# A graph-network kernel: prologue, turns and tail reordered, lane one-hots laid out lane by lane

## What was changed

- Prologue: the window ranges are made ahead of the attributes' fields; the table keeps one packed word for each window (first tile, number of tiles times 256), and the running sum is kept in registers. The variance's epsilon is added on VectorE, not on GpSimd. W is folded with a_src and a_dst beforehand, so that one matmul per node tile gives Wh and s_d straight from hT; the row scores follow behind the first window. All weights are transposed here.
- Lane one-hots: `lane_hot` is stored lane by lane ([lane, tile]) and made in nine operations from 16-bit operands with steps of one; TensorE reads one tile of it with a stride of 162 elements.
- Turns: the cell offsets `cell_w` are made on VectorE, not on GpSimd; the reads of the ranges stand behind the weighing; a window's closing matmuls have 2 columns, not 320.
- Tail: degrees of tiles 2 to 9 move behind the first cell's gates; the last turns move behind the branch.

```diff
-        lane_hot = carve([ETP, P], BF16, 2)
+        lane_hot = carve([P, ETP], BF16, 2)
...
-        def edge_tiles(eng, j):
-            return (eng.value_load(table[0:1, 0, j:j + 1]),
-                    eng.value_load(table[0:1, 1, j:j + 1]),
-                    eng.value_load(table[0:1, 2, j:j + 1], min_val=0, max_val=SLOTS))
+        def edge_tiles(eng, j, ahead):
+            word = eng.value_load(table[0:1, j:j + 1], min_val=0, max_val=256 * (ETP + 1))
+            first, tiles = eng.snap(word & 255), eng.snap(word >> 8)
+            return (first, tiles, ahead), eng.snap(ahead + tiles)
...
 # GpSimd
-            def window_cells(j, half):
-                if later(j, 2):
-                    pool.wait_ge(K.window, j - 1)
-                g.tensor_tensor(cell_w[:, half], fields[:, 2],
-                                base_w[:, bass.ds(j, 1)].to_broadcast([P, ETP]), ALU.subtract).then_inc(K.cellw, 1)
...
             def norm_scale(r):
-                pool.wait_ge(S0.stats, r + 1)
-                g.tensor_tensor(var_e[:], mv[:, :, 1], eps[:], ALU.add).then_inc(S0.var, 1)
                 pool.wait_ge(S0.var, r + 1)
                 g.tensor_tensor(rstd[:], var_e[:], power[:], ALU.pow).then_inc(S0.rstd, 1)
...
 # ScalarE
-            for J in range(NT + 1):
-                turn(J)
-            weights(0)
-            weights(1)
-            degrees(0, 4)
-            turn(NT + 1)
-            weights(2)
-            weights(3)
-            degrees(4, 8)
-            turn(NT + 2)
-            degrees(8, 10)
+            turn(0)
+            act.wait_ge(S0.s_ps, 1)
+            a.activation(s_rows[:], smallf[:, 0:NP], ACT.Identity, bias=proj[:, 2:3]).then_inc(S0.s_rows, 1)
+            for J in range(1, NT + 2):
+                turn(J)
+            degrees(0, 2)
...
             with act.If(1 - flag):
+                turn(NT + 2)
                 first_cells(lambda: attn_out(NT - 1, NT - 1))
+            degrees(2, 6)
+            degrees(6, 10)
...
 # VectorE
+            def variances(r):
+                dve.wait_ge(S0.stats, r + 1)
+                v.tensor_scalar(var_e[:], mv[:, :, 1], EPS, None, ALU.add).then_inc(S0.var, 1)
...
+            def window_cells(j, half):
+                if j >= 2:
+                    dve.wait_ge(K.pair, ends[j - 2])
+                v.tensor_scalar(cell_w[:, half], fields[:, 2], -float(CELLS * j), None, ALU.add).then_inc(K.cellw, 1)
...
-            part = ETP // LANE_PARTS
-            for k in range(0, ETP, part):
-                v.tensor_tensor(lane_hot[:, k:k + part],
-                                iota[:, 0:P].unsqueeze(1).to_broadcast([P, part, P]),
-                                fields[:, 0, k:k + part].unsqueeze(2).to_broadcast([P, part, P]),
-                                ALU.is_equal).then_inc(S0.lanes, 1)
-                if k == 0:
-                    layernorm(0)
+            window_cells(0, 0)
+            window_cells(1, 1)
+            layernorm(0)
+
+            for k in range(0, ETP, LANE_PART):
+                last = v.tensor_tensor(lane_hot[:, :, k:k + LANE_PART],
+                                       lanes16[:, k:k + LANE_PART].unsqueeze(1).to_broadcast([P, P, LANE_PART]),
+                                       lane_no[:], ALU.is_equal)
+            last.then_inc(S0.lanes, 1)
...
                 if there(J - 1):
                     read_digits(J - 1)
-                for j in (2 * J + 1, 2 * J + 2):
-                    if j < NW:
-                        ranges[j] = edge_tiles(dve, j)
+                if there(J + 1):
+                    window_cells(2 * J + 2, 0)
                 if there(J - 2):
                     weigh(J - 2)
+                next_range(2 * J + 1)
+                next_range(2 * J + 2)
...
 # TensorE
-            for lo, hi in spans():
-                last = mm(smallf[:, lo:hi], wT[:, W_GAT], hT[:, lo:hi], start=True, stop=True)
-            last.then_inc(S0.WhT_ps, 1)
...
             for i in range(NT):
-                mm(psD[:, i:i + 1], WhT[:, i * P:(i + 1) * P], bcol[:, A_DST:A_DST + 1], start=True, stop=True,
-                   skip_group_check=True)
...
-            for i in range(NT):
-                last = t_.transpose(smallf[:, i * P:(i + 1) * P], WhT[:, i * P:(i + 1) * P], ident[:])
-            last.then_inc(S0.Wh_T, 1)
+                o = small[:, i // 3, i % 3 * (P + 1):(i % 3 + 1) * (P + 1)]
+                mm(o, hT[:, i * P:(i + 1) * P], w_gat[:], start=True, stop=False, skip_group_check=True)
+                last = mm(o[:, 0:P], ones[0:1, :], brow[B_W:B_W + 1], start=False, stop=True, skip_group_check=True)
+            last.then_inc(S0.Wh_ps, 1)
...
-                                          lane_hot[:, bass.ds(tile + slot, 1)].rearrange("p a l -> p (a l)"),
+                                          lane_hot[:, :, bass.ds(tile + slot, 1)].rearrange("p l a -> p (l a)"),
...
                 for b in range(2):
-                    last = mm(big[:, 2 * half + b, 0:HALF], zero16[:, 0:P], zero16[:], start=False, stop=True,
+                    last = mm(big[:, 2 * half + b, 0:2], zero16[:, 0:P], zero16[:, 0:2], start=False, stop=True,
                               skip_group_check=True)
...
-            weights(0)
-            weights(1)
-            count_turn(NT - 1)
-            aggregate(NT - 3)
-            degrees(0, 4)
-            prob_turn(NT - 2, NT)
-            weights(2)
-            weights(3)
-            degrees(4, 8)
-            aggregate(NT - 2)
+            degrees(0, 1)
+            turn(NT)
             pe.wait_ge(V.total, 1)
...
-            prob_turn(NT - 1, NT)
-            degrees(8, 10)
+            aggregate(NT - 2)
+            degrees(1, 2)
...
                     if c >= 2:
                         nodes_turn(c - 2)
+                degrees(2, 3)
                 nodes_turn(NCH - 2)
                 nodes_turn(NCH - 1)
+                degrees(3, 10)
```

More of the change, by code:

```diff
@@ L39 @@
 GROUP = 6
-LANE_PARTS = 3
+LANE_PART = 18
 SIXTH = 10923
@@ L87, in build @@
         iota = sb("iota", [P, CELLS], F16)
+        lanes16 = sb("lanes16", [P, ETP], F16)
         iota_w = sb("iota_w", [P, NW], F32)
@@ L182, in build @@
         hT = sb("hT", [P, NP], F32)
-        WhT = sb("WhT", [P, NP], F32)
+        probT = sb("probT", [P, NP], F32)
+        w_gat = sb("w_gat", [P, P + 1], F32)
+        b_cols = sb("b_cols", [P, P], F32)
+        proj = sb("proj", [P, 4], F32)
+        dst_bias = sb("dst_bias", [P, 1], F32)
         Wh = sb("Wh", [P, NT, P + 1], F32)
         attn = sb("attn", [P, NT, P], F32)
-        probT = WhT
-        biasT = WhT
+        biasT = probT
         stats = sb("stats", [P, NT, 6], F32)
@@ L273, in degree_bank @@
         def degree_bank(n):
-            return big[0:TYPES, 2 + n // 4 % 2]
+            return big[0:TYPES, (2, 1, 0)[(n + 2) // 4]]
         @block.sync
@@ L391, in _ @@
             a.copy(fields[:, 0:2], psC.rearrange("p (f k) -> p f k", f=2)[:, :, 0:ETP]).then_inc(S0.fields, 1)
+            a.copy(lanes16[:], psC[:, 0:ETP])
             a.copy(fields[:, 2], psD[:, 0:ETP]).then_inc(S0.fields, 1)
@@ L449, in degrees @@
                 act.wait_ge(K.deg, hi)
-                a.copy(deg[:, lo * P:hi * P], degree_bank(lo)[:, 0:(hi - lo) * P]).then_inc(K.degsb, 1)
+                a.copy(deg[:, lo * P:hi * P], degree_bank(lo)[:, (lo + 2) % 4 * P:(lo + 2) % 4 * P + (hi - lo) * P]).then_inc(K.degsb, 1)
             def turn(J):
@@ L466, in turn @@
                     excesses(J - 1)
-            def weights(k):
-                act.wait_ge(S0.w_T, 2 + k)
[L470 to L475, removed]
+            act.wait_ge(S0.w_T, 1)
+            a.copy(w_gat[:, 0:P], psA[:, 0:P])
+            a.copy(wT[:, W_RES], psA[:, P:2 * P]).then_inc(S0.w_sb, 1)
+            a.copy(bcol[:], psA[:, 2 * P:2 * P + NB]).then_inc(S0.bias_sb, 1)
+            act.wait_ge(C.const, 6 + TYPES)
+            act.wait_ge(S0.bias_sb, 1)
+            a.activation(b_cols[:], ones[:], ACT.Copy, scale=bcol[:, B_W:B_W + 1]).then_inc(S0.b_cols, 1)
+            act.wait_ge(S0.proj_ps, 1)
+            a.copy(proj[:], psA[:, 0:4]).then_inc(S0.proj, 1)
+            act.wait_ge(S0.proj, 1)
+            act.wait_ge(L.ab, 16)
+            a.copy(w_gat[:, P:P + 1], proj[:, 1:2])
+            a.activation(dst_bias[:], proj[:, 3:4], ACT.Identity, bias=ab_col[:, 0:1])
+            a.activation(a_rows[:], ones[:], ACT.Copy, scale=proj[:, 0:1]).then_inc(S0.folded, 1)
+            for k in range(4):
+                act.wait_ge(S0.w_T, 2 + k)
+                a.copy(wT[:, 2 + 4 * k:6 + 4 * k], big[:, k].rearrange("p (m o) -> p m o", o=P)).then_inc(S0.w_sb, 1)
             layernorm_relu(0)
@@ L478, in _ @@
             a.copy(hT[:], smallf[:, 0:NP]).then_inc(S0.h_sb, 1)
[L479 to L483, removed]
-            act.wait_ge(S0.s_ps, 1)
[L485 to L489, removed]
-            for J in range(NT + 1):
-                turn(J)
-            weights(0)
-            weights(1)
-            degrees(0, 4)
```

(149 more changed lines are left out.)

33 lines of the change are left out of this document (7 added, 26 removed).

## What the kernel has to compute

```python
h = relu(layernorm(x))
Wh = h @ W.T + b_W                       # attention layer
s_s, s_d = Wh @ a_src, Wh @ a_dst
e = leaky_relu(s_s[src] + s_d[dst] + a_b[0], 0.2)
m = segment_max(e, dst); ex = exp(e - m[dst])
attn = ex / segment_sum(ex, dst)[dst]
h_prime = segment_sum(attn[:, None] * Wh[src], dst) + h @ res_W.T + res_b
x = x + gru(h_prime, h)
h = relu(layernorm(x))                   # gated layer, etypes = argmax(edge_attr_4)
h0 = h
for _ in range(4):
    trans = einsum('nd,tod->tno', h0, W_edge) + b_edge
    h0 = gru(segment_sum(trans[etypes, src], dst), h0)
x = x + h0
```

## The kernel as it stood

| what | before |
| --- | --- |
| median of three runs | 586.27 us (581.45 to 586.57) |
| the profiled execution: time, span | 584.53 us, 582.7 us |
| PE busy | 478.6 us (82%) |
| PE weight loads busy | 385.0 us (66%) |
| DVE busy | 267.2 us (46%) |
| ACT busy | 183.3 us (31%) |
| POOL busy | 34.2 us (6%) |
| chain that ended last, by engine | PE 62%, DVE 19%, issue 7%, DVE's sequencer 5%, ACT 3%, POOL 2% |
| mean granted TensorE clock | 0.959 |

### Its profile

How to read it: one execution, slowest core, us unless ns; L and a number is a source line. 1 busy time by engine, 2 the same in 40 slices (tenths; PEclk the granted TensorE clock), 3 DMA queues, 4 the chain that set the end, 5 groups by cost and what they waited for, 6 DMA issues and landing times.

```text
span 582.7 us, 9927 instructions
## 1 busy us (share of the span) xinstructions
PE 478.6 (82%) x3672; PEld 385.0 (66%) x3672; DVE 267.2 (46%) x618; ACT 183.3 (31%) x291; POOL 34.2 (6%) x50
## 2 busy tenths in 40 slices
PE   0146887687777779779659999899998999999995
PEld 0024453454555559769338889788997889888893
DVE  6793888888888883204720122302222122302224
ACT  0042005546576675213241222212222122312221
POOL 2560010000001100000100000000000000000000
PEclk9998988899999999979759999999999999999998
DMA  6000000000000000000000000000000000000001
GB/s 159 1 0 0 1 0 1 2 1 1 1 2 1 1 1 3 3 3 1 0 5 1 0 1 2 1 1 1 1 1 3 1 1 1 1 1 1 1 1 44
DMA packets 5846, 3.65 MB, mean 6 GB/s; under 512 B 499, under 2 KB 5640, under 8 KB 5796
## 3 DMA queue, kind: packets, MB, share of 16 engines
q1 hardware_dynamic: 3188, 1.76, 1.2%
q10 hardware_dynamic: 2608, 1.19, 0.8%
HBM read 2.31 MB, written 0.64 MB: 5 GB/s over the span
## 4 chain that ended last, share of the span: by engine, by line
PE 62%; DVE 19%; issue 7%; DVEq 5%; ACT 3%; POOL 2%; DMA 1%; SPq 0%; POOLq 0%; ACTq 0%
PE big L1259 29%; DVE cell_hot L717 6%; PE small L1269 6%; PE big L1038 4%; PE big L1080 4%; DVE exp_a L756 2%; DVE absent L739 2%; DVEq L254 2%; PE small L1148 2%; PE small L1142 2%; PE small L1146 2%; PE small L1147 2%; PE small L1144 2%; PE small L1143 2%; ACT hn L398 1%
## 5 line engine op out<-in xcount | busy, mean ns | idle before, releaser
L1259 PE MATMUL big<-nibbles,store 128*128 128x256 fp8e4 (+1 forms) x1624 | 180.2, 272 | 6.7 <-DVE store L910 3.4
L1259 PEld LDWEIGHTS big<-nibbles,store 128*128 128x128 f16 x1624 | 159.5, 99 | 25.3 <-issue 7.5
L1038 PE MATMUL big<-cell_hot,store 128*128 128x320 bf16 x420 | 77.9, 321 | 26.1 <-DVE cell_hot L717 25.3
L717 DVE TENSOR_SCALAR cell_hot<-iota,cell_w,fields 128x640 bf16<-128x640 f16 x210 | 77.7, 440 | 19.4 <-PEq L1109 8.7
L1038 PEld LDWEIGHTS big<-cell_hot,store 128*128 x420 | 36.3, 103 | 67.4 <-issue 54.4
L565 ACT ACTIVATE store<-big 128x1024 f32<-128x1024 f32 x20 | 20.5, 1025 | 106.3 <-PE big L1259 106.3
L910 DVE SCALAR_TENSOR_TENSOR store<-small,store 128x256 f16<-128x256 f32 x20 | 8.5, 424 | 91.3 <-ACT store L570 91.1
L806 DVE SCALAR_TENSOR_TENSOR store<-store 128x256 f32<-128x256 f32 x25 | 10.6, 425 | 76.0 <-ACT store L511 76.0
L1269 PE MATMUL small<-store,wT 128*128 128x256 f32 x160 | 37.8, 379 | 0.0
L509 ACT ACTIVATE store<-small,gb 128x256 f32<-128x256 f32 x22 | 10.4, 474 | 73.4 <-PE small L1148 73.4
L1269 PEld LDWEIGHTS small<-store,wT 128*128 128x128 f32 x160 | 28.8, 190 | 3.2
(11 more groups left out here) (196 smaller groups left out, 573.5 us busy)
## 6 DMA issues: line engine op xcount, KB each, us to landing
xn<-in_x SPq DMA_DIRECT2D x1, 576.0 KB
out<-wn SPq DMA_DIRECT2D x4, 128.0 KB
store<-in_edge_attr SPq DMA_DIRECT2D x1, 256.0 KB
wn<-in_L_gnn_W_edge ACTq DMA_DIRECT2D x1, 256.0 KB, 6.9
wn<-in_L_gnn_Wi ACTq DMA_DIRECT2D x1, 192.0 KB, 4.9
wn<-in_L_gnn_Wh_g ACTq DMA_DIRECT2D x1, 192.0 KB, 7.0
wn<-in_L_gnn_W_ih ACTq DMA_DIRECT2D x1, 192.0 KB, 7.4
wn<-in_L_gnn_W_hh ACTq DMA_DIRECT2D x1, 192.0 KB, 7.4
```

Of the source, the lines that this page charges most:

```text
L717: last = v.tensor_scalar(cell_hot[:, slot], iota[:], cell_w[:, half, bass.ds(tile + slot, 1)], fields[:, 1, bass.ds(tile + slot, 1)], ALU. ...
L1038: last = mm(big[:, 2 * half + b, 0:HALF], lane_hot[:, bass.ds(tile + slot, 1)].rearrange("p a l -> p (a l)"), cell_hot[:, slot, b * HALF:( ...
L1259: last = mm(big[:, q + t // 2, (t % 2) * CH:(t % 2) * CH + w], h16[parity][:, i, part], A8[:, t % 2, i, c * CH:c * CH + w, t // 2], start= ...
```

## A guess before measuring

It took the serial chain ahead of the first window, VectorE's pace in the turns and degree blocks ahead of the residual as bounds; gains of 17, 14 and 15 us sum to 46, so 586.3 - 46 = 540 us, range 522 to 564.

## Timing with the edit

| what | before | after |
| --- | --- | --- |
| median | 585.78 us (581.45 to 586.57, 4 runs) | 558.09 us (557.4 to 558.83, 4 runs) |
| the profiled execution: time, span | 584.53 us, 582.7 us | 557.4 us, 555.2 us |
| PE busy | 478.6 us | 471.2 us |
| PE weight loads busy | 385.0 us | 404.7 us |
| DVE busy | 267.2 us | 261.5 us |

What follows compares the result with a forecast made beforehand.

Steps and rivals of the forecast that it cites:

- Prologue: forecast 17: Stretch up to the first window: a shorter chain ahead of it, less delay from score rows, was to gain 17 us.
- I put the window near 36 us: Prologue: the first window, which started at 56.28 us before, was to start near 36 us after the chain was shortened.
- Score rows: forecast 4 us lost behind the first window: Prologue: score rows, taken off the chain, were to delay the second window by about 4 us.
- Lane one-hots: forecast 6 to 11 us: Prologue: VectorE's one-hots, 22.2 us before, were to take perhaps 6 to 11 in 16 bits and no longer be last.
- Strided weights: feared at 12 us: Lane matrix as TensorE weights: if 420 loads of 103 ns double and matmuls wait, some 12 us return.
- The other fear: Strongest way to slower: strided loads add 135 ns to each of 420 matmuls, 57 us, ending near 597 us.
- Turns: forecast 14: Nine turns paced by VectorE: hiding register reads was to gain 1.5 us a turn, 14 us in all.
- the 2.3 us to hide: Turns: VectorE's six register reads between pair_sum's end at 119.38 and the exponentials at 121.69 us, mostly hidden behind the weighing.
- the nine equal turns of 1.5: Turns: each of nine turns was to gain 1.5 us, the reads hidden less the new cell offsets.
- the forecast's 0.5 us for two cell offsets: Turns: making two cell offsets on VectorE, new there, was to cost about 0.5 us.
- Tail: forecast 15: Ahead of the residual: eight degree blocks, 18 us, and weight transposes leave, about 5 us come back; gain 15 us.
- about 5 us come back: Tail: of 18 us moved mostly into TensorE's supposed idle stretch, about 5 return because ScalarE copies the degrees before the norm.

## Review

### Why the prediction was right in its way and too high in its gain

The kernel takes 558.09 us, inside the range (522 to 564) and the right way, but the gain is 27.7 us and not the 46 that the sum had. The main cause of the gain is what was forecast, a shorter path at three places: 8.2 us up to VectorE's first operation on a finished turn (the first read of the digits), 9.3 us in the nine turns that follow, and 8.6 us net in the tail. Two of these were put to the test. In a late turn the number of register reads on VectorE's path carries the gain: with three used reads of the window ranges for each window put back ahead of the weighing (the multiplications that weigh a turn's edges) the kernel took 575.4 us. With the eight degree blocks back ahead of the residual it took 565.38 us. The prologue's gain is read from the trace. Each of the three terms was too large.

- **Prologue: forecast 17, measured 8.2.** The main step was right: the variance add that took 7.23 us on GpSimd is 0.17 us on VectorE, and the norm's scale is there at 22.19 us, where it was there at 30.36. The step that failed is "I put the window near 36 us": it opened at 47.69. Three costs had no term in the forecast; together they are more than the 11.7 us that it missed by, since 36 us left some room for the projection.
  - *The projection.* From hT (the transposed input of the projection) to the first window 18.2 us became 14.5, no more, although three steps became one. Its 40 passes took 14.5 us, at a granted clock of 0.50 and with weights of 128 rows and of one row in turn. With the ten bias matmuls put behind the ten main ones the same passes took 9.2 us at the same clock, and the kernel 552.22 us. So 5.4 us of it come from the order. The clock is the other part: at 0.50 a run of 20 aggregation passes took 4.64 us and at full clock 2.40, so 40 such passes would take some 4.8 us (an estimate from these rows), where 9.2 were measured. The Trainium skill, "TensorE: Matmul & The Clock Gate", section "LDWEIGHTS (loading the stationary operand)", says that a weight load's time goes by columns and not by rows; the trace agrees, with the bias matmuls behind the 20 loads of one row took 4.34 us and the 20 of 128 rows 4.37.
  - *The weights.* Sixteen weight transposes moved here from the tail, and ScalarE copies them, and the folded columns, ahead of the norm: it began the norm at 25.36 us, 3.2 us after the scale was there. The forecast has these transposes only as a gain of the tail. No run isolates them.
  - *The index table.* GpSimd's table of 2304 indices (4.30 us) held a VectorE operation for 3.56 us where it took 0.29, and the transposes of the edge fields began at 17.04 us, not at 14.29. With the table and the new one-hots left out the window opened 2.0 us earlier.
- **Score rows: forecast 4 us lost behind the first window, measured 2.3.** Their matmuls, now between the first two windows, take 2.3 us; the stretch from the first window to the first read of the digits grew by only 0.4 us.
- **Lane one-hots: forecast 6 to 11 us and "no longer last".** They took 11.5, and they were not last. The Trainium skill, "VectorE: DVE Perf Modes", section "What auto-detection actually checks", lets a two-source operation take two elements at a time if all its tensors are 16-bit with steps of one; the trace agrees, 0.55 ns an element (11.5 us for nine times 2304) against 1.07 (7.425 us for 6912). For the time it is worth nothing here: with the one-hots of 21.9 us put back the kernel took 556.48 us, not clear of the change's 558.09, because they would be done at 41.1 us and the window opens behind the projection. So the new layout adds nothing in this kernel, and the gain comes from the other parts of the change.
- **Strided weights: feared at 12 us, measured none.** The loads rose from 103 to 144 ns, and late turns with contiguous loads were no shorter (12.46 us against 12.45): the chain of waits runs mostly through VectorE there. The other fear, 135 ns more for each of 420 matmuls, rests on no row; a load grew by 41 ns, and the nine turns did not lose by it (122.3 us, and 123.5 with contiguous loads).
- **Turns: forecast 14, measured 9.3.** The mechanism was right: VectorE waits for fewer register reads. The terms that were mis-sized are the 2.3 us to hide and the nine equal turns of 1.5. The 2.3 us were counted from 119.38 us as the end of pair_sum (VectorE's sum ahead of the reads), but it ran to 119.89, and the reads began under it: VectorE's idle time was 1.80 us. Less the forecast's 0.5 us for two cell offsets this leaves 1.3, and late turns gained 1.23 (13.68 to 12.45 us). From pair_sum's start to the weighing 2.63 us became 0.99, and 0.30 us of idle time came up behind the weighing, where the reads now stand. The first turns, which have other waits besides, gained only 0.8 to 0.9 each in the first three, and the nine 1.03 on average. The number of reads matters more than their place: with one read for each window ahead of the weighing a late turn took 12.78 us and the kernel 563.01, with three used ones 14.16 and 575.4. The closing matmuls of 2 columns and the cell offsets' move were not tested by themselves; but the reads put back cost a late turn 1.71 us, more than the 1.23 gained, so that nothing of this gain is left for them.
- **Tail: forecast 15, measured 8.6, and 1.4 from the message steps.** The stretch ahead of the residual gave even 20.1 us. The step that failed is "about 5 us come back": 11.5 came back. It rests on "TensorE's idle stretch from 277.5 to 296.3", which is a misreading: in these 18.8 us the chain of waits shows other engines, but TensorE was busy for 11.1 of the 19 us from 278 to 297, and its longest gap was 2.8 us. Blocks of 18 us had no room there, and the last transposes of the first layer stand in its middle. Only one block was put ahead of them; the other seven began at 248.95 us, took 15.74, and ScalarE's copy behind them held the norm from 253.41 to 265.19 us. With these seven cut to one matmul each, which leaves out most of the counts, the kernel took 546.18 us, 11.9 less.

### What to carry to other kernels

A stretch in which the chain of waits shows other engines is not idle time of this one: read its own busy time there, ask which of its instructions the moved work would stand behind, and which queue waits for its result. In the same way the length of a step in the chain is not that of the operation. Work that leaves one stretch arrives in another: the weights' copies left the tail and now stand ahead of the first norm. Price a folded matmul at the clock that the stretch gets after the change, and keep matmuls of very different height in runs of their own. Faster work that ends before what it runs beside has no worth, but its helpers (here an index table on GpSimd) can still stand on the path.

### What the runs showed of the hardware that was not expected

- Float32 matmul passes whose weights have 128 rows and one row in turn took 0.36 us each, in runs of one kind 0.23 us, at the same granted clock of 0.50. At each change of height the weight loads paused for 0.22 or 0.23 us.
- A GpSimd index fill of 4.30 us held a VectorE operation of 0.29 us for 3.56 us; it ended at 7.82 us, 0.15 us after the fill. The other way round, GpSimd's add on 128x10 elements took 7.22 us beside a VectorE one-hot operation that ended 0.06 us before it, and 0.21 us at the second norm, where VectorE was idle.
- A read of a register from the table took some 0.3 us on VectorE's sequencer. Three used reads for each window, ahead of the weighing, left VectorE idle for 2.00 us a turn; with one read for each window behind the first weighing operations 0.30 us were left.
- 16-bit weights read with a stride of 162 elements (324 bytes) loaded in 144 ns, contiguous ones in 103 ns.
